# Moving the values projections of the next step from units 9 and 15 to units 7 and 9

### What does this kernel compute?

```python
q = hidden_states @ Wq
k, v = jnp.split(hidden_states @ Wkv, 2, axis=-1)
# for each batch and head
scores = jnp.einsum('bid,bjd->bij', q, k) * scale
probs = jax.nn.softmax(scores, axis=2)
out = jnp.einsum('bij,bjd->bid', probs, v)
# heads side by side
x = x + out @ Wo + bo
```

### Which lines change?

Piece 4, the first half of the next step's values, is projected in unit 7 and not in 9; piece 5, the second half, in unit 9 and not in 15. TensorE, ScalarE and the order of the side bank follow the list.

```diff
-    PIECE_AT = [2, 4, 6, 11, 9, 15]
+    PIECE_AT = [2, 4, 6, 11, 7, 9]
```

### Where does the old version spend its time?

The page is one execution under the profiler, slowest core; times in us unless marked ns, Lnnn a source line. Parts: engine busy times, 40 slices in busy tenths (PEclk is TensorE's granted clock), DMA queues, the critical chain, the costliest instruction groups (busy, mean ns, idle before and its releaser), DMA issues. The chain is left out here.

```text
span 1431.8 us, 20360 instructions
## 1 busy us (share of the span) xinstructions
PE 1273.7 (89%) x6408; PEld 770.4 (54%) x6408; DVE 1242.2 (87%) x2063; ACT 815.1 (57%) x1354; POOL 609.9 (43%) x729
## 2 busy tenths in 40 slices
PE   5989999987669999999999999999996489999998
PEld 3434444443445455454554554554542468888886
DVE  6878888753698999999999999999994779999998
ACT  2156666663465566666666665666652256666665
POOL 3312222111255677666766667676664011111110
PEclk9989999996789999999999999999998689999999
DMA  6701111000156667766676676677654067667672
GB/s 190 252 17 45 31 31 31 1 2 1 30 149 157 163 160 184 184 168 163 164 180 168 172 179 159 159 188 180 168 151 114 17 154 169 146 156 158 144 160 64
DMA packets 69802, 182.97 MB, mean 128 GB/s; under 512 B 17984, under 2 KB 27840, under 8 KB 65536
## 3 DMA queue, kind: packets, MB, share of 16 engines
q1 hardware_dynamic: 57264, 148.04, 41.5%
q0 software_dynamic: 12288, 33.57, 9.4%
q10 hardware_dynamic: 144, 0.07, 0.0%
HBM read 54.07 MB, written 9.96 MB: 45 GB/s over the span
## 5 line engine op out<-in xcount | busy, mean ns | idle before, releaser
L1059 ACT ACTIVATE a_probs<-a_scores,a_neg_max 128x1024 f32<-128x1024 f32 x256 | 285.1, 1114 | 189.4 <-DVE a_neg_max L960 186.7
L960 DVE TENSOR_REDUCE a_neg_max<-a_scores 128x1 f32<-128x1024 f32 x256 | 307.4, 1201 | 34.4 <-PE a_scores L886 33.5
L971 DVE STREAM_TRANSPOSE a_turned<-a_probs 128x1024 f32<-128x1024 f32 x256 | 315.0, 1230 | 1.7 <-ACT a_probs L1059 0.6
L1104 POOL COPY a_probsT<-a_turned 32x1024 f32<-32x1024 f32 x256 | 264.8, 1034 | 13.6
L899 PE MATMUL a_out_ps<-a_probsT,a_v 128*64 128x512 f32 x1024 | 244.8, 610 | 9.7 <-DMA a_probsT<-a_turned 9.2
L885 PE MATMUL a_scores<-a_k_hi,a_q 128*128 128x512 f32 x512 | 218.1, 426 | 23.4 <-ACT a_probs L1059 19.8
L587 ACT ACTIVATE a_probsT<-a_slots 128x1024 f32<-128x1024 f32 (+1 forms) x192 | 153.2, 810 | 112.3 <-PE a_slots L409 110.9
L886 PE MATMUL a_scores<-a_k_lo,a_q 128*128 128x512 f32 x512 | 203.1, 397 | 0.0
L1102 POOL DMA_DIRECT2D a_probsT<-a_turned x256 | 125.4, 496 | 144.6 <-issue 93.0
L1404 POOL TENSOR_TENSOR moe_w_lo<-moe_w,moe_w_hi 128x384 fp32r<-128x384 f32 x33 | 43.4, 1315 | 269.4 <-ACT moe_w_hi L1370 269.4
L885 PEld LDWEIGHTS a_scores<-a_k_hi,a_q 128*128 128x128 f32 x512 | 97.4, 190 | 92.6 <-issue 41.8
(11 more groups left out here) (196 smaller groups left out, 2275.5 us busy)
## 6 DMA issues: line engine op xcount, KB each, us to landing
a_probsT<-a_turned SPq DMA_DIRECT2D x512, 128.0 KB, 3.5
a_probsT<-a_turned POOLq DMA_DIRECT2D x256, 128.0 KB, 3.4
moe_comb<-comb_dram SPq DMA_DIRECT2D x64, 512.0 KB, 6.5
a_k_hi<-a_k_hi SPq DMA_DIRECT2D x64, 128.0 KB, 2.7
a_k_lo<-a_k_lo SPq DMA_DIRECT2D x64, 128.0 KB, 2.7
moe_w<-moe_w_dram SPq DMA_DIRECT2D x33, 192.0 KB, 4.9
a_q<-stacks_dram SPq DMA_DIRECT2D x32, 128.0 KB, 2.7
a_k<-stacks_dram SPq DMA_DIRECT2D x8, 512.0 KB, 4.1
```

Of the source, the lines that this page charges most:

```text
L960: nc.vector.tensor_reduce(neg_max[:, i:i + 1], scores[:, u % plan.SLOTS, :], axis=AX.X, op=ALU.max, negate=True).then_inc(max_ready, 1)
L971: nc.vector.transpose(turned[:, m % plan.TURNED, :, :, t, :], probs[:, u % plan.PROBS, :].rearrange("p (k c i) -> p c k i", c=4, i=32)).th ...
L1059: nc.scalar.activation(probs[:, u % plan.PROBS, :], scores[:, u % plan.SLOTS, :], ACT.Exp, bias=neg_max[:, j:j + 1], accum_out=sums[:, n % ...
L1104: nc.gpsimd.tensor_copy(in_place(m, a, a), as_turned(m, a, a)).then_inc(band_kept, 1)
```

### How long did it take before?

| what | before |
| --- | --- |
| median of 3 runs | 1429.98 us (1427.86 to 1436.53) |
| the profiled execution | 1433.55 us, span 1431.8 us |
| TensorE (PE) busy | 1273.7 us, 89% of the span |
| VectorE (DVE) busy | 1242.2 us, 87% |
| ScalarE (ACT) busy | 815.1 us, 57% |
| GpSimd (POOL) busy | 609.9 us, 43% |
| one step, 736.20 to 780.00: PE, DVE, ACT busy | 40.63, 42.00, 28.16 of 43.80 us |

### Faster or slower?

About level: a run takes 0.35% more time than it did.

| kernel | median | executions | ratio to before, 95% interval |
| --- | --- | --- | --- |
| before | 1427.95 us | 20 | |
| after | 1434.51 us (1426.8 to 1440.0) | 20 | 1.0035 [1.002, 1.0051] |

0.35% of 1428 us is 5.0 us. The profiled execution of after took 1440.0 us, its span is 1438.3 us. It is one of the longer executions of this kernel, so the two spans must not simply be subtracted. The windows view cuts each span at the first and the last row maximum of the second attention. These are the rows of after: stretch, its length, busy time of each engine with the number of instructions, then granted clock of TensorE, DMA share, GB/s.

What follows compares the result with a forecast made beforehand. VectorE was taken to set the pace. Of 2.5 us added at unit 7, 1.9 us is absorbed; the 0.3 to 0.6 us left, over 15 steps, adds 5 to 9 us to 1430: 1436 us, range 1427 to 1447.

Steps and rivals of the forecast that it cites:

- VectorE sets the pace, and only its waits count: From 480 to 1050 us, VectorE is the pacing engine and waits only 1.7 us of each 43.8 us step.
- Taking the projection out of unit 15 gains nothing: Units 14 and 15: VectorE's waits of 1.02 and 0.62 us stay, their scores being issued ahead of unit 15's projection.
- TensorE waits 1.1 us for the side bank, and the projection takes 1.39 us: Unit 7: waiting for ScalarE's copy and the added projection put 2.5 us in front of the piece at 774.67.
- TensorE's idle time up to unit 11, where piece 3 (queries) is projected, absorbs 1.9 of these 2.5 us, and the 0.3 to 0.6 us left over pass into TensorE's backlog and VectorE's wait at unit 14: After unit 7: idle times of 0.55, 0.77 and some 0.55 us absorb 1.9 us; the remainder lengthens unit 14's wait.
- 5 to 9 us in all, 1436 us: Whole kernel: the loss left in each of 15 projecting steps adds 5 to 9 us to 1430, giving 1436 us.
- The way to a faster kernel, an exponential 0.5 us earlier at unit 15: Unit 15: ScalarE's earlier exponential shortens a hidden wait in 15 steps, unit 7 absorbs everything: 1422 us; no separate chance given.

### Why the prediction came out: the size was right, the place was not

The main cause of the 0.35% is the order of TensorE's instructions around unit 7. Scores are issued two units ahead, so the projection put there stands between those of units 9 and 10. It waits 0.99 us for ScalarE's copy to leave the side bank and then runs 1.39 us; the scores of unit 10 come only then, and VectorE, which paces the stage, waits 0.25 us for them in every step. A step of the second attention takes 44.09 us instead of 43.73. With the scores of unit 10 issued ahead of that projection, and nothing else altered, the kernel took 1427.77 us, a ratio of 1.0006 [0.9990, 1.0022] to before, where the change took 1.0035 [1.0020, 1.0051].

- *VectorE sets the pace, and only its waits count*: right. TensorE's waits for the copy came to 12.9 us over 13 steps; with nine of twelve matmuls of that projection left out they stayed, 13.0 us, while the time went back to that of before (ratio 1.0000).
- *Taking the projection out of unit 15 gains nothing*: right. VectorE's two old waits, for the scores that TensorE issues in its passes 14 and 15, are 1.02 and 0.62 us as before. With the move into unit 7 alone, the piece of unit 15 left where it was, the ratio was 1.0026 and 1.0034 in two series, with both it was 1.0035. With three quarters of the piece of unit 15 left out of the kernel before, the stage was 692.2 and 693.2 us in two series, against 693.4, and the time was no shorter in either.
- *TensorE waits 1.1 us for the side bank, and the projection takes 1.39 us*: right, 0.99 and 1.39 us.
- *TensorE's idle time up to unit 11, where piece 3 (queries) is projected, absorbs 1.9 of these 2.5 us, and the 0.3 to 0.6 us left over pass into TensorE's backlog and VectorE's wait at unit 14*: this step failed. Nothing reached the backlog. Piece 3 still waited 0.28 us for VectorE's addition into x (0.77 before), and the wait at unit 14 kept its 1.02 us. The balance was drawn once, at the end of the stretch from unit 7 to 11, where TensorE did catch up. But VectorE takes something from TensorE inside that stretch as well. Before the change the scores of unit 10 lay ready for 2.3 us when VectorE came to them. They ended 0.92 us behind those of unit 9 before the change, and 3.52 us behind them after it, so they were put back by 2.6 us: 0.99 of waiting, 1.39 of projection, and 0.2 that the rows do not split further. The 0.3 us by which this exceeds 2.3 is the new wait, 0.25 us in the trace.
- *5 to 9 us in all, 1436 us*: measured 5.0 us by the ratio, and a median of 1434.51 us. The size came out because the loss of a step, 0.36 us, lay within the 0.3 to 0.6 us named. Since the two come from different places, this agreement is luck in part.
- *The way to a faster kernel, an exponential 0.5 us earlier at unit 15*: ScalarE was not what VectorE waited for there, before or after, and no gain was seen.

The Trainium skill, Perfetto Trace Analysis, section "Matmuls", advises that independent groups of matmuls rotate through different PSUM banks, so that the evacuation of one overlaps with the next group. The trace agrees with it: all pieces share the one side bank, and a piece just behind another waits 0.99 us for the evacuation, while the scores, on other banks, ran in that time once they were issued first. No run here gives the pieces a second bank.

### What carries over to other kernels?

When work is put into the stream of an engine with slack, check every result that the pacing engine takes from it behind that point, one by one, and how long each has lain ready; a sum of idle time up to the end of the stretch hides a consumer in the middle. An instruction that will wait for a buffer is better issued behind those that are wanted soon and don't need it. And where the effect looked for is a third of a per cent, compare the length of the touched stage, and of one step of it, in the traces beside the times.

### What did the runs show of the hardware?

A wait of 0.25 us cost VectorE 0.32 us. Without a wait its instructions start a little before the one ahead ends in the profile: in the kernel with the scores first, the transpose at 764.68 lasts 1.25 us, and the row maximum starts at 765.85, 1.17 us behind its start. In after the two starts are 1.49 us apart, 772.47 and 773.96. So a short wait also loses the overlap of some 0.08 us. The rest of the 0.36 us of a step comes just behind: the transpose starts 1.14 us behind a row maximum that waited (773.96 to 775.10), and 1.11 us behind one that did not (768.79 to 769.90 before the change).

The granted clock of TensorE was 0.99 of full speed over the second attention in both profiles, and 0.91 to 0.93 in the stretches ahead of it and behind it, where it changes from execution to execution. Executions of the kernel before with a mean clock of 0.952 and 0.953 took over 10 us more than those with 0.963, twice the effect of the change. One series of twelve executions, of the kernel before with three quarters of the piece of unit 15 left out, gave a ratio of 1.0038 that a second series put at 1.0007; half of the first difference went with a lower mean clock.
